# Transposing softmax probabilities by DMA instead of on TensorE, in one layer of a four-layer kernel

## The chip, the cores and the metric

The kernel runs on one core of a Trainium2 chip. The core has five engines that each run their own list of instructions: TensorE (PE in the profile; matmuls, with PEld for its weight loads), VectorE (DVE), ScalarE (ACT), GpSimd (POOL) and SyncE (SP, which here only issues DMAs). They meet through semaphores: an instruction adds to one when it is done, and another engine waits until it has reached a count. The metric is the device time of one execution in microseconds (us), the median of the runs.

## The reference, cut to what matters

Four layers follow one another on x of shape (8, 256, 32, 32): two multi-head attention layers, one attention layer with a single head, and a whitening and colouring with a second image. The change is in the third, for each of the 8 batches:

```python
h = _group_norm(x, gn_w, gn_b)                       # (256, 1024) per batch
hf = h.reshape(B, C, H * W)
q = jnp.einsum('oc,bcn->bno', qw, hf) + qb
k = jnp.einsum('oc,bcn->bno', kw, hf) + kb
v = jnp.einsum('oc,bcn->bno', vw, hf) + vb
w_ = jax.nn.softmax(jnp.einsum('bnc,bmc->bnm', q, k) * scale, axis=-1)   # 1024 x 1024
o = jnp.einsum('bnm,bmc->bnc', w_, v)
o = jnp.einsum('oc,bnc->bon', ow, o) + ob[None, :, None]
return x + o.reshape(B, C, H, W)
```

The scores come out with queries on the partitions, so that the softmax runs along a row; the product with v needs the probabilities with keys on the partitions. So each 1024 x 1024 matrix of probabilities is transposed.

## The kernel before, in words

The function `single_head_layer` (from L1058) writes out the program of each engine by hand. A matrix that needs more precision than f16 is held as two f16 halves, high and low (the rest), and a product is three matmuls: high x high, high x low, low x high. The product of wv and wo is made beforehand, so that v already holds the output projection.

A batch (`batch`, one on each engine) has eight steps, i = 0 to 7, one for each block of 128 queries; step 3 below means i = 3. In a step TensorE computes the scores of block i (`scores`, L1299, matmuls at L1309: twelve of 512 columns), then the step's items, and between the items it transposes the probabilities of the block before (`turn`, L1315, at L1321). One turn is 16 transposes of 128x128, eight of the high half into the PSUM tile t_ps0 and eight of the low half into t_ps1.

The items fill the steps after a fixed table (`STEP_ITEMS`), the turn standing between the two parts:

- step 0: v0, v1, turn, v2, v3 (L1256 to L1258)
- steps 1 and 2: out_before0 and out_before1, turn (the second half of the output of the batch before; L1276 to L1278, 24 matmuls each)
- step 3: k0, k1, turn, k2, k3 for the next batch (L1266 to L1268, six matmuls each)
- step 4: q0, q1, turn
- step 5: out0 (the first half of this batch's output), turn, gn0, gn1 (small matmuls for the next group norm, L1248)
- step 6: out1, turn
- step 7: q2, q3, turn

All items share two PSUM banks in turn, `item_ps`; an item may start when the one two places before it has been read (semaphore `item_free`). Of a v, k or q item ScalarE reads the high half (L1180, L1185), and then DVE makes the low half (L1370, L1376) and frees the bank; of an output item DVE adds it to X (L1383). Scores have two PSUM buffers, s_ps.

The softmax of block i runs on the other engines while TensorE goes on: DVE takes the maximum of each row (L1456), ScalarE the exponential with its sum (L1213), DVE the reciprocal (L1464, L1467), ScalarE scales (L1220) and casts to the high half prob_part0 (L1223), POOL subtracts to get the low half prob_part1 (L1163). After the turn ScalarE copies t_ps0 into probT (`take_turned`, L1199), and DVE copies t_ps1 (L1405). probT has a half for blocks 0 to 3, read by out, and one for blocks 4 to 7, read by out_before in the next batch. DVE also runs the links of the next group norm (`norm_coefficients`), some at each place marked `link` of steps 6 and 7.

Every engine runs its list in order. On ScalarE the exponential of a step stands ahead of that step's k, q or v parts, and the copy of the turn stands behind the cast and ahead of the second part's items (in step 4, ahead of the scaling). The first six batches run in a hardware loop of three rounds of two batches; the last two are written out. SP has no work in this layer before the change.

Of the kernel before, what the change touches and what calls it, by code (L numbers as in the profile page):

```python
# [14 lines left out]
F32 = mybir.dt.float32  # L15
# [6 lines left out]
P = 128  # L22
# [1035 lines left out]
def single_head_layer(nc, t):  # L1058
# [6 lines left out]
    with ExitStack() as ctx:  # L1065
        def sb(name, shape, dt):
            return ctx.enter_context(nc.sbuf_tensor(name, shape, dt))

        def sem(name):
            return ctx.enter_context(nc.semaphore(name))  # L1070
# [23 lines left out]
              "small": t["gn_small"]}  # L1094
        credit = sb("s_credit", [P, 9], F32)
# [3 lines left out]
        t_ps = [ctx.enter_context(nc.psum_tensor(f"t_ps{i}", [P, JB, P], F16)) for i in range(2)]  # L1099

# [21 lines left out]
        prob_low = sem("prob_low")  # L1122
        high_turned, low_turned = sem("high_turned"), sem("low_turned")
        high_taken = sem("high_taken")
        low_taken = sem("low_taken")
        bias_added = sem("bias_added")
# [10 lines left out]
        def step_count(n, i):  # L1137
            return n * BLOCKS + (i + 1)

        block = ctx.enter_context(nc.Block())  # L1140

        @block.gpsimd
        def _(pool):
            def split_h(n, k):
                pool.wait_ge(h_made, n * CB + (k + 1))
                nc.gpsimd.tensor_tensor(h_part[1][:, k, :], h_full[:, k, :], h_part[0][:, k, :],
                                        ALU.subtract).then_inc(h_split, 1)

            for k in range(CB):
                split_h(0, k)  # L1150

            for j in range(2):
                nc.gpsimd.memset(prob_part[1][j][:], 0.0).then_inc(zero_made, 1)
                nc.gpsimd.memset(probT[1][j][:], 0.0).then_inc(zero_made, 1)
                nc.gpsimd.memset(v_part[1][j][:], 0.0).then_inc(zero_made, 1)
            nc.gpsimd.memset(credit[:, 2:3], 0.0).then_inc(prob_low, 2)
            def batch(n, e):
                for i in range(BLOCKS):
                    if i in (1, 2) and not is_last_batch(n):
                        split_h(n + 1, i - 1)  # L1160
                    pool.wait_ge(prob_high, step_count(n, i))
                    pool.wait_ge(low_taken, step_count(n, i))
                    nc.gpsimd.tensor_tensor(prob_part[i % 2][1][:], prob[i % 2][:], prob_part[i % 2][0][:],  # L1163
                                            ALU.subtract).then_inc(prob_low, 1)

            with pool.Fori(0, B // 2 - 1) as it:
                for e in range(2):
                    batch(it * 2 + e, e)
            batch(B - 2, 0)
            batch(B - 1, 1)  # L1170

        @block.scalar
        def _(act):
# [19 lines left out]

            def take_turned(n, i):

                act.wait_ge(high_turned, n * BLOCKS + (i + 2))
                i = i % BLOCKS
                at = slice(i % Q_PER_HALF * P, (i % Q_PER_HALF + 1) * P)
                nc.scalar.copy(probT[i // Q_PER_HALF][0][:, :, at], t_ps[0][:]).then_inc(high_taken, 1)  # L1199

            for i in range(2):
                nc.scalar.activation(credit[:, 4 + i:5 + i], gmat[:, 0:1], ACT.Exp).then_inc(exp_done, 1)
            nc.scalar.copy(credit[:, 6:7], gmat[:, 0:1]).then_inc(high_taken, 1)
            for x, item in enumerate([("k", j) for j in range(4)] + [("q", j) for j in range(4)]):
                high_part(0, 0, item, x % 2, CB + x + 1, x + 1)
            act.wait_ge(zero_made, 6)

            def batch(n, e):
                for i in range(BLOCKS):
                    at = i % 2  # L1210
                    act.wait_ge(max_made, step_count(n, i))
                    act.wait_ge(prob_low, step_count(n, i))
                    nc.scalar.activation(prob[at][:], s_ps[at][:].rearrange("p h n -> p (h n)"), ACT.Exp,  # L1213
                                         scale=ATT_SCALE, bias=neg_max[:, at:at + 1],
                                         accum_out=row_sum[:, at:at + 1]).then_inc(exp_done, 1)
                    step_items(n, e, items_of(n, i, 0))
                    if i == Q_PER_HALF:
                        take_turned(n, i - 1)
                    act.wait_ge(inv_made, step_count(n, i))
                    nc.scalar.activation(prob[at][:], prob[at][:], ACT.Identity,  # L1220
                                         scale=inv_sum[:, at:at + 1]).then_inc(prob_made, 1)
                    act.wait_ge(prob_made, step_count(n, i))
                    nc.scalar.copy(prob_part[at][0][:], prob[at][:]).then_inc(prob_high, 1)  # L1223
                    if i != Q_PER_HALF:
                        take_turned(n, i - 1)
                    step_items(n, e, items_of(n, i, 1))
# [5 lines left out]
            batch(B - 1, 1)  # L1232
            take_turned(B, -1)

        @block.tensor
        def _(pe):
# [44 lines left out]
            def step_items(n, e, items):  # L1281
                for item in items:
                    what, j = item
                    if what == "gn":
                        emit_item(n + 2, e, item, item_place(n, item) % 2, item_count(n, item))
                        continue
                    if what in ("k", "q") and j == 0:
                        pe.wait_ge(h_split, n * CB + 2 * CB)
                    if what in ("out", "out_before") and j == 0:

                        through = step_count(n, Q_PER_HALF) + 1 if what == "out" else step_count(n, 0) + 1
                        pe.wait_ge(high_taken, through)
                        pe.wait_ge(low_taken, through)
                        if what == "out":
                            pe.wait_ge(item_free, item_count(n, ("v", 3)) + 2)
                    emit_item(n, e if what in ("v", "out") else 1 - e, item, item_place(n, item) % 2,
                              item_count(n, item))
# [16 lines left out]

            def turn(n, i):  # L1315

                pe.wait_ge(prob_low, n * BLOCKS + (i + 3))
                for j, (turned, taken) in enumerate(((high_turned, high_taken), (low_turned, low_taken))):
                    pe.wait_ge(taken, n * BLOCKS + (i + 2))
                    for jb in range(JB):  # L1320
                        last = nc.tensor.transpose(t_ps[j][:, jb, :], prob_part[i % 2][j][:, jb * P:(jb + 1) * P],  # L1321
                                                   ident16[:])
                    last.then_inc(turned, 1)


            for m in range(CB):
# [15 lines left out]
            pe.wait_ge(wov_split, 2)  # L1342
            pe.wait_ge(zero_made, 6)
            def batch(n, e):
                for i in range(BLOCKS):
                    scores(n, e, i)
                    step_items(n, e, items_of(n, i, 0))
                    turn(n, i - 1)
                    step_items(n, e, items_of(n, i, 1))
# [5 lines left out]
            batch(B - 1, 1)  # L1355
            turn(B, -1)
            pe.wait_ge(high_taken, B * BLOCKS + 2)
            pe.wait_ge(low_taken, B * BLOCKS + 2)
            for m in range(CB):
# [3 lines left out]
        def _(dve):  # L1363
# [36 lines left out]

            def take_turned(n, i):
                dve.wait_ge(low_turned, n * BLOCKS + (i + 2))
                i = i % BLOCKS
                at = slice(i % Q_PER_HALF * P, (i % Q_PER_HALF + 1) * P)
                nc.vector.tensor_copy(probT[i // Q_PER_HALF][1][:, :, at], t_ps[1][:]).then_inc(low_taken, 1)  # L1405

            def chain_of(n):
# [8 lines left out]
            nc.vector.memset(credit[:, 0:2], 0.0).then_inc(item_free, 2)  # L1416
            nc.vector.memset(credit[:, 3:4], 0.0).then_inc(low_taken, 1)
            dve.wait_ge(item_free, 2)
# [24 lines left out]
            dve.wait_ge(wov_split, 2)  # L1443
            dve.wait_ge(zero_made, 6)
            def batch(n, e):
                for i in range(BLOCKS):
# [21 lines left out]
                    link(4)  # L1468
                    take_turned(n, i - 1)
                    link(3)  # L1470
# [19 lines left out]
            batch(B - 1, 1)  # L1490
            take_turned(B, -1)
            for m in range(CB):
# [485 lines left out]
```

## Time and profile before

| | us |
|---|---|
| median of 3 runs | 2924.17 |
| the three runs | 2917.87, 2924.17, 2924.82 |
| the profiled execution | 2917.72 |
| its span, first to last instruction | 2915.7 |
| PE busy over the span | 2625.6 (90%) |
| DVE busy | 2034.8 (70%) |
| POOL busy | 1727.3 (59%) |
| ACT busy | 1689.0 (58%) |
| mean granted clock of PE | 0.967 |

The profile is of one execution. Its times are counted from the first instruction; the single-head layer's steps lie between about 2115 and 2686 us. A granted clock of 1.0 is 2.4 GHz, one of 0.5 is 1.2 GHz. The records of matmuls overlap, since a matmul starts while the one before it still drains, so the time a group takes is read from start to start. A row of the timeline stands for a run of like instructions; what it has in brackets is how long the engine was idle before it and what ended that.

### The profile page before, as it was taken

To read this page: it belongs to the slowest core of one execution; us is meant where nothing else is said; L and a number is where in the kernel's file an instruction comes from. 1 tells how busy PE (TensorE), PEld (TensorE's weight loads), DVE (VectorE), ACT (ScalarE), POOL (GpSimd) and SP (SyncE) were. 2 spreads that over 40 slices of the span, in tenths; PEclk is the share of its full clock that TensorE was granted. 3 is DMA by queue.
4 is the path that set the end of the run, shared out by engine and by line. 5 is a ranking of instruction groups with operands and counts; after the bars stand their busy time and mean duration, and the time that the engine had idled before them with its cause. 6 is when DMAs were issued, how large, how long until landed. Compare 5 with 4: busy or idle time off the path is not lost. (4 is left out here: it accounts for less than half of the span.)

```text
span 2915.7 us, 71090 instructions
## 1 busy us (share of the span) xinstructions
PE 2625.6 (90%) x26258; PEld 1404.1 (48%) x26258; DVE 2034.8 (70%) x2376; ACT 1689.0 (58%) x2956; POOL 1727.3 (59%) x1146
## 2 busy tenths in 40 slices
PE   3698999999999999999989999999699999996989
PEld 1244444444444444444444444444344555553986
DVE  6787887878778787887878878785355555653444
ACT  1366666666666666666666666667356556565202
POOL 3376777777677777777767777778623323322230
PEclk7799999999999999999999999999899999998999
DMA  4011111011110101111011110111000000001432
GB/s 166 23 24 24 35 29 28 23 24 24 29 40 23 24 23 24 43 26 24 24 24 35 28 30 23 24 24 38 1 1 2 1 1 1 1 1 35 109 89 115
DMA packets 76686, 92.10 MB, mean 32 GB/s; under 512 B 14528, under 2 KB 47296, under 8 KB 75968
## 3 DMA queue, kind: packets, MB, share of 16 engines
q1 hardware_dynamic: 76352, 87.37, 11.4%
q8 instruction: 244, 4.00, 0.6%
q14 instruction: 90, 0.74, 0.1%
HBM read 28.33 MB, written 8.39 MB: 13 GB/s over the span
## 5 line engine op out<-in xcount | busy, mean ns | idle before, releaser
L437 POOL TENSOR_TENSOR pair_sum<-probs 128x1024 f32<-128x1024 f32 x512 | 1212.4, 2368 | 552.1 <-ACT probs L511 552.1
L511 ACT ACTIVATE probs<-ring_ps 128x512 f32<-128x512 f32 x2048 | 1112.0, 601 | 600.1 <-PE ring_ps L704 595.8
L849 DVE TENSOR_REDUCE part_max<-quad_ps 128x4 f32<-128x2048 f32 x512 | 1169.4, 2284 | 225.0 <-PE quad_ps L694 220.1
L704 PE MATMUL ring_ps<-q_stack,k_stack 97*128 97x256 f16 x4096 | 642.7, 278 | 7.7 <-ACT probs L511 5.9
L716 PE MATMUL avs_ps<-probs,v_keys 128*32 128x256 f32 x8224 | 559.6, 390 | 2.2 <-POOL pair_sum L437 2.2
L704 PEld LDWEIGHTS ring_ps<-q_stack,k_stack 97*128 97x128 f16 x4096 | 306.3, 98 | 389.6 <-issue 221.5
L1163 POOL TENSOR_TENSOR prob_part<-prob,prob_part 128x1024 f16<-128x1024 f32 x64 | 136.1, 2126 | 384.6 <-ACT prob_part L1223 384.6
L694 PE MATMUL quad_ps<-k_high,q_high 32*128 32x512 f16 x2048 | 208.6, 397 | 132.6 <-DVE part_max L849 91.8
L721 PE MATMUL avs_ps<-pair_sum,ones 128*32 128x256 f32 x4112 | 319.7, 383 | 0.0
L716 PEld LDWEIGHTS avs_ps<-probs,v_keys 128*32 128x32 f32 x8224 | 216.5, 110 | 204.6 <-issue 103.8
L1309 PE MATMUL s_ps<-ks,qs 128*128 128x512 f16 x768 | 179.6, 384 | 13.6 <-DVE qs L1376 7.8
L694 PEld LDWEIGHTS quad_ps<-k_high,q_high 32*128 32x128 f16 x2048 | 51.8, 91 | 283.7 <-DVE part_max L849 187.7
L721 PEld LDWEIGHTS avs_ps<-pair_sum,ones 128*32 128x32 f32 x4112 | 135.0, 111 | 91.3 <-issue 4.9
L1220 ACT ACTIVATE prob<-prob,s_inv_sum 128x1024 f32<-128x1024 f32 x64 | 73.5, 1149 | 120.5 <-DVE s_inv_sum L1467 120.5
L1213 ACT ACTIVATE prob<-s_ps,s_neg_max 128x1024 f32<-128x1024 f32 x64 | 71.3, 1114 | 107.0 <-DVE s_neg_max L1459 107.0
L655 PE MATMUL ring_ps<-shared,W 128*128 128x512 f16 x256 | 99.8, 390 | 35.2 <-POOL shared L424 35.2
L1309 PEld LDWEIGHTS s_ps<-ks,qs 128*128 128x128 f16 x768 | 73.9, 100 | 95.1 <-issue 17.0
L881 DVE STREAM_TRANSPOSE turned_sum<-avs_sb 128x256 f32<-128x256 f32 x129 | 56.9, 441 | 89.3 <-ACT avs_sb L529 89.3
L529 ACT COPY avs_sb<-avs_ps 128x512 f32<-128x512 f32 x129 | 75.8, 588 | 66.0 <-PE avs_ps L721 66.0
L1276 PE MATMUL item_ps<-probT,vs 128*128 128x512 f16 x272 | 104.4, 384 | 0.8 <-ACT probT L1199 0.8
L1277 PE MATMUL item_ps<-probT,vs 128*128 128x512 f16 x272 | 104.2, 383 | 0.0
L1278 PE MATMUL item_ps<-probT,vs 128*128 128x512 f16 x272 | 104.1, 383 | 0.0
(249 smaller groups left out, 3631.0 us busy)
## 6 DMA issues: line engine op xcount, KB each, us to landing
q_stack<-q_high SPq DMA_DIRECT2D x256, 64.0 KB, 2.0
k_stack<-k_high SPq DMA_DIRECT2D x256, 64.0 KB, 2.0
style<-style_in SPq DMA_DIRECT2D x16, 1024.0 KB, 10.1
X<-x_in SPq DMA_DIRECT2D x8, 1024.0 KB, 15.6
q_stack<-q_low SPq DMA_DIRECT2D x128, 64.0 KB, 2.0
k_stack<-k_low SPq DMA_DIRECT2D x128, 64.0 KB, 2.0
out<-X SPq DMA_DIRECT2D x8, 1024.0 KB, 4.0
probs<-w_in SPq DMA_DIRECT2D x2, 1024.0 KB, 8.7
```

Source lines behind the costliest of these rows:

```text
L437: nc.gpsimd.tensor_tensor(pair_sum[step % 2][:], probs_of[:, :, 0:QUARTER], probs_of[:, :, QUARTER:2 * QUARTER], ALU.add).then_inc(add_don ...
L511: nc.scalar.activation(probs[step % 4][:, g, :], bank_of(s, step, g, is_last(u)), ACT.Exp, scale=HEAD_SCALE).then_inc(act_free, 1)
L694: last = nc.tensor.matmul(quad_ps[:, g, :], q_high[s][at, i * P:(i + 1) * P], k_high[s][at, half * HALF:(half + 1) * HALF], start=True, st ...
L704: last = nc.tensor.matmul(out[:, kb * QUARTER:(kb + 1) * QUARTER], k_stack[s][0:MAX_ROW + 1, g, j * P:(j + 1) * P], q_stack[s][0:MAX_ROW + ...
L716: nc.tensor.matmul(avs_ps[at, 0:QUARTER], v_keys[s][:, 2 * pair + kb, at], probs[step % 4][:, g, kb * QUARTER:(kb + 1) * QUARTER], start=( ...
L721: last = nc.tensor.matmul(avs_ps[g * D:(g + 1) * D, QUARTER:2 * QUARTER], ones[:], pair_sum[step % 2][:, g, :], start=False, stop=(pair == ...
L849: nc.vector.reduce_max(part_max[:, :, i, half], quad_ps[:], AX.X).then_inc(quad_free, 1)
L1163: nc.gpsimd.tensor_tensor(prob_part[i % 2][1][:], prob[i % 2][:], prob_part[i % 2][0][:], ALU.subtract).then_inc(prob_low, 1)
L1276: nc.tensor.matmul(out, v1, p1, start=(jb == 0), stop=False)
L1277: nc.tensor.matmul(out, v1, p2, start=False, stop=False)
L1278: last = nc.tensor.matmul(out, v2, p1, start=False, stop=(jb == JB - 1))
L1309: last = nc.tensor.matmul(s_ps[i % 2][:, half, :], q_part[e][qx][:, k, at], k_part[e][kx][:, k, half * HALF:(half + 1) * HALF], start=(k = ...
```

## The change

The turns of TensorE, the two copies and the two PSUM tiles t_ps are taken out. In their place SP issues two transposing DMAs in each step, from prob_part straight into probT: the high half when ScalarE has cast it, the low half when POOL has made it. Each adds 16 to a semaphore when it has landed; there is one for each half and each of the two prob_part buffers (even and odd steps). SP waits, before it overwrites a half of probT, until the outputs that read it are done (steps 0 and 4).

What waits now: ScalarE, before its cast of step i, for the high transpose of step i - 2 (same buffer); POOL, before its subtraction, for the low transpose of step i - 2; TensorE, before out and out_before, for all transposes of the half that it reads. Two of POOL's six zeroing instructions at the start and the first turn of zeros are dropped.

```diff
+        def turned_count(n, i):
+            return n * (16 * BLOCKS // 2) + 16 * (i // 2 + 2)
+
+        @block.sync
+        def _(sp):
+            def turn(n, i):
+
+                half = i // Q_PER_HALF
+                at = slice(i % Q_PER_HALF * P, (i % Q_PER_HALF + 1) * P)
+                if i == 0:
+                    sp.wait_ge(item_full, item_count(n, ("out", 1)) - ITEMS)
+                if i == Q_PER_HALF:
+                    sp.wait_ge(item_full, item_count(n, ("out_before", 1)))
+                sp.wait_ge(prob_high, step_count(n, i))
+                sp.dma_start_transpose(probT[half][0][:, :, at], prob_part[i % 2][0][:]).then_inc(high_turned[i % 2], 16)
+                sp.wait_ge(prob_low, step_count(n, i) + 2)
+                sp.dma_start_transpose(probT[half][1][:, :, at], prob_part[i % 2][1][:]).then_inc(low_turned[i % 2], 16)
...
             for j in range(2):
-                nc.gpsimd.memset(prob_part[1][j][:], 0.0).then_inc(zero_made, 1)
                 nc.gpsimd.memset(probT[1][j][:], 0.0).then_inc(zero_made, 1)
...
                     pool.wait_ge(prob_high, step_count(n, i))
-                    pool.wait_ge(low_taken, step_count(n, i))
+                    if i >= 2:
+                        pool.wait_ge(low_turned[i % 2], turned_count(n, i - 2))
+                    else:
+                        pool.wait_ge(low_turned[i % 2], n * (16 * BLOCKS // 2) + 16)
...
-            def take_turned(n, i):
-
-                act.wait_ge(high_turned, n * BLOCKS + (i + 2))
-                i = i % BLOCKS
-                at = slice(i % Q_PER_HALF * P, (i % Q_PER_HALF + 1) * P)
-                nc.scalar.copy(probT[i // Q_PER_HALF][0][:, :, at], t_ps[0][:]).then_inc(high_taken, 1)
...
                     act.wait_ge(prob_made, step_count(n, i))
+                    if i >= 2:
+                        act.wait_ge(high_turned[at], turned_count(n, i - 2))
+                    else:
+                        act.wait_ge(high_turned[at], n * (16 * BLOCKS // 2) + 16)
                     nc.scalar.copy(prob_part[at][0][:], prob[at][:]).then_inc(prob_high, 1)
-                    if i != Q_PER_HALF:
-                        take_turned(n, i - 1)
...
-                        through = step_count(n, Q_PER_HALF) + 1 if what == "out" else step_count(n, 0) + 1
-                        pe.wait_ge(high_taken, through)
-                        pe.wait_ge(low_taken, through)
+                        for x in range(2):
+                            through = turned_count(n, 2 + x) if what == "out" else n * (16 * BLOCKS // 2) + 16
+                            pe.wait_ge(high_turned[x], through)
+                            pe.wait_ge(low_turned[x], through)
...
-            def turn(n, i):
-
-                pe.wait_ge(prob_low, n * BLOCKS + (i + 3))
-                for j, (turned, taken) in enumerate(((high_turned, high_taken), (low_turned, low_taken))):
-                    pe.wait_ge(taken, n * BLOCKS + (i + 2))
-                    for jb in range(JB):
-                        last = nc.tensor.transpose(t_ps[j][:, jb, :], prob_part[i % 2][j][:, jb * P:(jb + 1) * P],
-                                                   ident16[:])
-                    last.then_inc(turned, 1)
...
                     scores(n, e, i)
                     step_items(n, e, items_of(n, i, 0))
-                    turn(n, i - 1)
                     step_items(n, e, items_of(n, i, 1))
...
                     link(4)
-                    take_turned(n, i - 1)
                     link(3)
```

## Rows read from the trace of the kernel before

**Rows 1.** Windows: the layer's steps; busy us (instructions) PE, PEld, DVE, ACT, POOL, clock, DMA
```profile
2115.55:2670.70 555.15, 521.91 (x3322) 281.49 (x3323) 309.83 (x732) 324.06 (x409) 165.54 (x78) 0.98 0.00 1
```

**Rows 2.** Groups by line in this layer; count | busy us, mean ns | idle before
```profile
L1321 PE MATMUL t_ps<-ident,prob_part 128*128 128x128 f16 x1040 | 70.1, 221 | 11.3 <-POOL prob_part L1163 11.3
L1199 ACT COPY probT<-t_ps 128x1024 f16<-128x1024 f16 x65 | 65.4, 1006 | 2.4 <-PE t_ps L1321 2.4
L1405 DVE COPY probT<-t_ps 128x1024 f16<-128x1024 f16 x65 | 44.0, 677 | 5.8 <-PE t_ps L1321 5.8
```

**Rows 3.** TensorE's timeline over the second batch; start us, us, engine, line
```profile
2187.52 2.76 PE L1309 MATMUL s_ps<-ks,qs 128*128 128x512 f16 x12 [1.27 <-DVE qs L1376]
...
2194.22 0.28 PE L1256 MATMUL item_ps<-wov_part,hs_part 128*128 128x256 f16 x1 [0.29 <-DVE vs L1370]
...
2221.07 0.39 PE L1266 MATMUL item_ps<-hs_part,wqk_part 128*128 128x512 f16 x1 [0.62 <-DVE ks L1376]
...
2223.67 2.75 PE L1309 MATMUL s_ps<-ks,qs 128*128 128x512 f16 x12
...
2226.53 0.39 PE L1266 MATMUL item_ps<-hs_part,wqk_part 128*128 128x512 f16 x1
...
2229.13 1.06 PE L1321 MATMUL t_ps<-ident,prob_part 128*128 128x128 f16 x16
2230.03 2.75 PE L1309 MATMUL s_ps<-ks,qs 128*128 128x512 f16 x12
2232.76 0.39 PE L1276 MATMUL item_ps<-probT,vs 128*128 128x512 f16 x1
...
2238.84 0.57 PE L1248 MATMUL item_ps<-s_gstat,gmat 128*128 128x12 f32 x4
2239.26 2.75 PE L1309 MATMUL s_ps<-ks,qs 128*128 128x512 f16 x12
...
2247.92 2.75 PE L1309 MATMUL s_ps<-ks,qs 128*128 128x512 f16 x12
...
2257.57 4.45 PE L1309 MATMUL s_ps<-ks,qs 128*128 128x512 f16 x12 [3.05 <-issue]
```

**Rows 4.** Timeline of ScalarE and DVE in the same batch, steps 4 to 7
```profile
2224.10 1.01 ACT L1199 COPY probT<-t_ps 128x1024 f16<-128x1024 f16 x1
...
2225.00 1.27 ACT L1185 ACTIVATE ks<-item_ps,vec 128x512 f16<-128x512 f32 x2
...
2238.14 0.69 DVE L1383 SCALAR_TENSOR_TENSOR X<-item_ps,X 128x512 f32 x1 [0.36 <-PE item_ps L1278]
...
2249.54 0.68 DVE L1405 COPY probT<-t_ps 128x1024 f16<-128x1024 f16 x1
2250.14 0.15 DVE L98 TENSOR_TENSOR gn_small<-gn_small 128x2 f32<-128x2 f32 x1
```

**Rows 5.** Windows around two batch ends, columns as rows 1; a third end, TensorE's timeline
```profile
2254.00:2262.00 8.00, 4.95 (x24) 2.10 (x22) 3.64 (x15) 3.91 (x5) 2.12 (x1) 0.79 0.02 4
2186.00:2194.00 8.00, 6.66 (x57) 4.41 (x54) 5.52 (x18) 5.79 (x8) 2.12 (x1) 1.00 0.01 2
...
2397.25 4.45 PE L1309 MATMUL s_ps<-ks,qs 128*128 128x512 f16 x12 [2.71 <-issue]
```

**Rows 6.** Timeline: POOL's low half in step 3 and at the end; the last output
```profile
2224.27 2.12 POOL L1163 TENSOR_TENSOR prob_part<-prob,prob_part 128x1024 f16<-128x1024 f32 x1 [5.21 <-ACT prob_part L1223]
...
2667.06 2.12 POOL L1163 TENSOR_TENSOR prob_part<-prob,prob_part 128x1024 f16<-128x1024 f32 x1 [3.45 <-ACT prob_part L1223]
...
2671.96 0.58 PE L1276 MATMUL item_ps<-probT,vs 128*128 128x512 f16 x1 [0.83 <-ACT probT L1199]
```

**Rows 7.** DMA issues (count, KB, us to landing); the window with style loads (last: GB/s)
```profile
q_stack<-neg_max SPq DMA_DIRECT2D x32, 8.0 KB, 1.8
...
q_stack<-q_high SPq DMA_DIRECT2D x256, 64.0 KB, 2.0
...
2690.00:2708.00 18.00, 10.09 (x37) 8.29 (x38) 7.71 (x6) 7.42 (x14) 1.09 (x1) 0.68 1.19 294
```

More of the change, by code:

```diff
@@ L1094, in single_head_layer @@
               "small": t["gn_small"]}
-        credit = sb("s_credit", [P, 9], F32)
+        credit = sb("s_credit", [P, 13], F32)
         s_ps = [ctx.enter_context(nc.psum_tensor(f"s_ps{i}", [P, IH, HALF], F32)) for i in range(2)]
         item_ps = ctx.enter_context(nc.psum_tensor("item_ps", [P, 2, HALF], F32))
-        t_ps = [ctx.enter_context(nc.psum_tensor(f"t_ps{i}", [P, JB, P], F16)) for i in range(2)]
         w_copied = sem("s_w_copied")
@@ L1122, in single_head_layer @@
         prob_low = sem("prob_low")
-        high_turned, low_turned = sem("high_turned"), sem("low_turned")
-        high_taken = sem("high_taken")
-        low_taken = sem("low_taken")
+        high_turned = [sem(f"high_turned{i}") for i in range(2)]
+        low_turned = [sem(f"low_turned{i}") for i in range(2)]
         bias_added = sem("bias_added")
@@ L1138, in step_count @@
             return n * BLOCKS + (i + 1)
+        def turned_count(n, i):
+            return n * (16 * BLOCKS // 2) + 16 * (i // 2 + 2)
         block = ctx.enter_context(nc.Block())
+        @block.sync
[11 more added lines that the diff above has]
+                sp.dma_start_transpose(probT[half][1][:, :, at], prob_part[i % 2][1][:]).then_inc(low_turned[i % 2], 16)
+            sp.wait_ge(zero_made, 4)
+            for n in range(B):
+                for i in range(BLOCKS):
+                    turn(n, i)
+            for i in range(2):
+                sp.wait_ge(high_turned[i], turned_count(B - 1, BLOCKS - 2 + i))
+                sp.wait_ge(low_turned[i], turned_count(B - 1, BLOCKS - 2 + i))
         @block.gpsimd
@@ L1152, in _ @@
             for j in range(2):
-                nc.gpsimd.memset(prob_part[1][j][:], 0.0).then_inc(zero_made, 1)
                 nc.gpsimd.memset(probT[1][j][:], 0.0).then_inc(zero_made, 1)
+                nc.gpsimd.memset(credit[:, 9 + j:10 + j], 0.0).then_inc(low_turned[j], 16)
+                nc.gpsimd.memset(credit[:, 11 + j:12 + j], 0.0).then_inc(high_turned[j], 16)
                 nc.gpsimd.memset(v_part[1][j][:], 0.0).then_inc(zero_made, 1)
@@ L1192, in step_items @@
                                   item_count(n, item), split_count(n, item))
-            def take_turned(n, i):
-                act.wait_ge(high_turned, n * BLOCKS + (i + 2))
-                i = i % BLOCKS
-                at = slice(i % Q_PER_HALF * P, (i % Q_PER_HALF + 1) * P)
-                nc.scalar.copy(probT[i // Q_PER_HALF][0][:, :, at], t_ps[0][:]).then_inc(high_taken, 1)
             for i in range(2):
                 nc.scalar.activation(credit[:, 4 + i:5 + i], gmat[:, 0:1], ACT.Exp).then_inc(exp_done, 1)
-            nc.scalar.copy(credit[:, 6:7], gmat[:, 0:1]).then_inc(high_taken, 1)
             for x, item in enumerate([("k", j) for j in range(4)] + [("q", j) for j in range(4)]):
                 high_part(0, 0, item, x % 2, CB + x + 1, x + 1)
-            act.wait_ge(zero_made, 6)
+            act.wait_ge(zero_made, 4)
             def batch(n, e):
@@ L1216, in batch @@
                     step_items(n, e, items_of(n, i, 0))
-                    if i == Q_PER_HALF:
-                        take_turned(n, i - 1)
                     act.wait_ge(inv_made, step_count(n, i))
@@ L1232, in _ @@
             batch(B - 1, 1)
-            take_turned(B, -1)
         @block.tensor
@@ L1342, in _ @@
             pe.wait_ge(wov_split, 2)
-            pe.wait_ge(zero_made, 6)
+            pe.wait_ge(zero_made, 4)
             def batch(n, e):
@@ L1355, in _ @@
             batch(B - 1, 1)
-            turn(B, -1)
-            pe.wait_ge(high_taken, B * BLOCKS + 2)
-            pe.wait_ge(low_taken, B * BLOCKS + 2)
+            for x in range(2):
+                pe.wait_ge(high_turned[x], turned_count(B - 1, BLOCKS - 2 + x))
+                pe.wait_ge(low_turned[x], turned_count(B - 1, BLOCKS - 2 + x))
             for m in range(CB):
@@ L1399, in step_items @@
                         low_part(e if what == "v" else 1 - e, item, bank, split_count(n, item))
[L1401 to L1405, printed above, removed]
             def chain_of(n):
@@ L1416, in _ @@
             nc.vector.memset(credit[:, 0:2], 0.0).then_inc(item_free, 2)
-            nc.vector.memset(credit[:, 3:4], 0.0).then_inc(low_taken, 1)
             dve.wait_ge(item_free, 2)
@@ L1443, in _ @@
             dve.wait_ge(wov_split, 2)
-            dve.wait_ge(zero_made, 6)
+            dve.wait_ge(zero_made, 4)
             def batch(n, e):
@@ L1468, in batch @@
                     link(4)
-                    take_turned(n, i - 1)
                     link(3)
@@ L1490, in _ @@
             batch(B - 1, 1)
-            take_turned(B, -1)
             for m in range(CB):
```

## The prediction

> **What bounds the kernel now.** I read the page first: TensorE is busy in most of the span, and of the three stages only the single-head layer is touched, so I turned to its own stretch. Between its first scores and its last turn TensorE is busy for 522 of 555 us at a granted clock of 0.98 [rows 1]; DVE, ScalarE and POOL are busy 310, 324 and 166 us there. This stage is TensorE's. The groups by line then say how much of it the change can take: 1040 transposes in 65 turns, and 65 copies each on ScalarE and DVE [rows 2]. Last I read TensorE's timeline over one whole batch (eight steps, "step 3" being i = 3), to see at which steps TensorE really has no gap, for a turn also fills time in which TensorE would wait anyway [rows 3].
>
> **What a turn costs.** It starts at 2229.13 and the next scores at 2230.03: 0.90 us of TensorE [rows 3]. All 65 of them would be 58.5 us. What each of the eight steps of a batch gives back, from the waits around its turn:
>
> - Steps 1 and 2 are scores, 24 output matmuls, turn, with no wait in between: the whole 0.90 each, 1.80.
> - Step 3: k2 starts at 2221.07 after 0.62 us of waiting for DVE's low part of k0 [rows 3]. That comes from the chain scores, maximum, exponential, k0 high, k0 low, and does not hang on the turn. Without the turn TensorE waits 1.5 us instead: gain 0. Step 0 is the same: v2 waits 0.29 for DVE, gain 0.
> - Step 4: the turn's 0.90 goes. Also q0 starts at 2226.53, although the twelve scores from 2223.67 (0.216 us each) are issued by 2226.26: it waits for k2, whose high part on ScalarE (2225.00) stands behind the removed copy (2224.10) [rows 3, 4]. That copy gone, the 0.27 goes too: 1.17.
> - Step 5: gn1 needs the bank of out0, which DVE's add frees at 2238.14 + 0.69 = 2238.83; the four small matmuls run from 2238.84 to the scores at 2239.26 [rows 3, 4]. Without the turn gn0 moves ahead, but gn1 still waits for the add: about 0.27.
> - Steps 6 and 7: step 6 has no wait and gives 0.90, but step 7 ends in a wait for DVE's low part of q3 (1.27 us before the scores at 2187.52). What DVE does between the output's add of step 6 and that low part sets the end of both; only DVE's copy leaves it (start 2249.54, 0.68 long, next instruction 0.60 later) [rows 3, 4]. Together 0.60.
>
> That is 3.84 us a batch, 26.9 in the seven full ones. The last batch has no k and q; steps 1 and 2 give 1.80 there. At its end the last low half is made at 2667.06 + 2.12 = 2669.18 and the last output starts at 2671.96 [rows 6]: 2.78 us, in whose place comes a DMA of about 3.6 (below) and 0.1: minus 0.9. Two batches end at a loop end, where TensorE takes 3.05 us from its last instruction to the scores at 2257.57 and 2.71 at the other [rows 3, 5]; step 7, from 2247.92, is 9.65 long there. With q3 ending about 5.4 after the scores' start plus that 3.05 it would be 8.45: 1.2 for step 7 beside the 0.90 of step 6, 1.5 more than counted, twice: 3.0.
>
> **What it costs.** First the clock. At 2187.52 TensorE had idled 1.27 us, its granted clock stayed 1.00, and the twelve scores took 2.76; at 2257.57 and 2397.25 it had idled 3.05 and 2.71, the clock went to 1.2 GHz for some of the stretch (0.79 in the mean), and they took 4.45 [rows 3, 5]. Without the turn the idle time before step 0 becomes 1.27 + 1.06 and 0.3 more (TensorE is 0.9 earlier, the chain 0.6), some 2.6 us, at all seven batch ends, far nearer to 2.71 than to 1.27. Five of them are not slowed now: 5 x 1.69 = 8.5 us.
>
> Second the DMAs: 64 steps x 2 transposes of 128x1024 f16 (256 KB), all on SP's queue, which has nothing else here (the stretch shows a DMA share of 0.00 [rows 1]). No row shows a transposing DMA. Latency: the 8 KB copy lands 1.8 us after its issue, the 64 KB one after 2.0 [rows 7]. Throughput: by the diff's shapes one transpose has 128 rows x 8 column blocks, 1024 runs of 256 B. The later load of the style image (runs of 128 f32, 512 B, by the layout of style_in) goes at 294 GB/s [rows 7], 1.74 ns a run, 1.8 us for 1024 of them. The near end is the bytes at that rate, 0.9 us; the far end is four 64 KB copies one after the other, 8 us. I take the runs: 1.8 us in the queue, 3.6 from issue to landing, since short runs are what a transpose shares with that row.
>
> The Trainium skill ("DMA: Bandwidth & Descriptors", Latency and other measured facts) gives transposing DMAs 261 GB/s on one kernel, 1.0 us for 256 KB; by it they land after 2.8 and the tail costs 0.8 less. No row here shows that.
>
> What hides 3.6 us: the low half of step 3 is ready at 2224.27 + 2.12 = 2226.39 and out0 of step 5 starts at 2232.76 [rows 3, 6], 6.4 us, of which step 4 gives up 1.17: 5.2 remain. The high half is issued 2.1 us before the low one and is through the queue by then. The other reader, out_before at step 1, has more. The new waits: ScalarE waits for the high transpose of step i-2 before its cast (behind it stand POOL's low half and the k parts that TensorE needs), POOL for the low one (behind it the next batch's split). Each was issued two steps, some 15 us, earlier, so they cost nothing unless the queue is the bound. SP's waits for the outputs of half a batch before are met steps earlier. POOL's dropped zeroing at the start and the dropped first turn lie before the first step's wait for DVE: nothing.
>
> **Sum.** 26.9 + 1.8 - 0.9 + 3.0 - 8.5 = 22.3 us off. The profiled execution took 2917.7 (span 2915.7 and 2.0 around it): 2895. The three runs shown lie at 2917.9, 2924.2 and 2924.8, so the median stands 6.5 above the profiled one; from it I would get 2902. I say 2898.
>
> **Rivals.**
> *The queue is the bound (slower).* If a transpose holds the queue q us, the stage becomes 12 us to the first half, 128 q, and 2 to land, against 556 now: 128 q - 542. It decides from q = 4.2 (half of a step). At q = 5 the time is 3015, at 8, the far end, about 3400. For it: nothing in the trace shows this kind of DMA, and its runs are half as long as the style load's. Against: q would have to be over twice what the runs give.
> A rule speaks for it. The Trainium skill ("VectorE: DVE Perf Modes", The three transpose paths) has 1309 ns for one 128x128 by the DMA crossbar against 390 on TensorE; were eight of these to follow one another, q would be 10.5 and the time about 3720. No row here shows the one or the other; as 1.8 us already go to a copy of 8 KB [rows 7], most of such a figure can be latency paid once, so I give it little.
> *The landing shows before out0 (no change).* With a free queue but a landing later than 5.2 us, each microsecond more is waited in each of eight batches: 8 us. At 8 us after issue the gain is gone: 2896 to 2918. For it: 5.2 leaves 1.6 over my 3.6. Against: both short copies land in 2.0.
> *All of it counts.* If the waits of steps 0, 3, 5 and 7 shrink with the turns, 65 x 0.90 comes off: 2859. Against it are the waits in the rows, which start from the scores.
>
> **How the numbers follow.** Forecast 0.55 (its own range 2884 to 2910), queue-bound 0.22, the crossbar figure 0.05, late landing 0.13, all of it 0.05. Within 0.3% (9 us, about what separates the runs shown) counts as no change. Faster: 0.53 + 0.05 + 0.04 = 0.62; same 0.02 + 0.08 = 0.10; slower 0.28. The range, 2884 to 3040, leaves out the gain of everything, q over 5.2 (half of that case) and the crossbar figure, 0.2 together.
>
> **What would show it.** Right: steps 1 and 2 each 0.90 shorter from scores to scores; step 3 as long as before, with TensorE idle 1.5 before k2; step 4, 6.36 long now, near 5.2; twelve scores in about 4.45 after every batch end; transposes landing in under 5 us, SP's queue idle between steps. Wrong: output matmuls that wait for a DMA, ScalarE waiting before its cast, a DMA that takes 4 us of the queue, or a clock that stays up over the 2.6 us.

## The result, and the profile after

The changed kernel takes 2889.72 us (median of 4 runs, 2885.57 to 2891.79), the kernel before beside it 2921.80 (4 runs, 2917.87 to 2924.82). The ratio is 0.9881, 95% interval 0.9869 to 0.9893: 1.2% faster. The profiled execution took 2891.79, its span 2890.1. The forecast was 2898, range 2884 to 3040.

The page's first part, busy time by engine of the changed kernel:

```profile
PE 2571.9 (89%) x25218; PEld 1347.3 (47%) x25218; DVE 1989.6 (69%) x2310; ACT 1630.0 (56%) x2890; POOL 1726.3 (60%) x1148
```

TensorE has lost 53.7 us of work and 1040 instructions, but the span lost only 25.6. The windows of the layer from the first scores to the last block's low half, and of about six batches within it (columns as in [rows 1]):

```profile
2118.31:2645.00 526.69, 466.85 (x2284) 226.03 (x2284) 268.67 (x668) 265.41 (x344) 164.27 (x78) 0.97 0.34 63
...
2195.88:2576.00 380.12, 346.09 (x1686) 166.26 (x1684) 203.15 (x494) 193.47 (x253) 123.15 (x58) 0.98 0.34 64
```

TensorE was busy 94% of this stretch before [rows 1], and 89% now. The DMA share went from 0.00 to 0.34. The DMA issues tell the rest of the new work (count, median us to landing):

```profile
probT<-prob_part SPq DMA_TRANSPOSE x128, 3.1
```

TensorE's timeline over the second batch answers [rows 3]; the last three rows are two later batch ends and the last output of the layer:

```profile
2186.54 2.76 PE L1329 MATMUL s_ps<-ks,qs 128*128 128x512 f16 x12 [2.96 <-DVE qs L1384]
2193.25 0.28 PE L1275 MATMUL item_ps<-wov_part,hs_part 128*128 128x256 f16 x1 [1.33 <-DVE vs L1378]
2195.88 2.75 PE L1329 MATMUL s_ps<-ks,qs 128*128 128x512 f16 x12
2203.65 2.75 PE L1329 MATMUL s_ps<-ks,qs 128*128 128x512 f16 x12
2211.42 2.75 PE L1329 MATMUL s_ps<-ks,qs 128*128 128x512 f16 x12
2218.28 0.39 PE L1285 MATMUL item_ps<-hs_part,wqk_part 128*128 128x512 f16 x1 [1.52 <-DVE ks L1384]
2220.88 2.75 PE L1329 MATMUL s_ps<-ks,qs 128*128 128x512 f16 x12
2226.06 2.75 PE L1329 MATMUL s_ps<-ks,qs 128*128 128x512 f16 x12
2234.78 0.39 PE L1267 MATMUL item_ps<-s_gstat,gmat 128*128 128x12 f32 x2 [0.66 <-DVE X L1391]
2235.02 2.75 PE L1329 MATMUL s_ps<-ks,qs 128*128 128x512 f16 x12
2242.79 2.75 PE L1329 MATMUL s_ps<-ks,qs 128*128 128x512 f16 x12
2251.10 2.76 PE L1329 MATMUL s_ps<-ks,qs 128*128 128x512 f16 x12 [2.96 <-DVE qs L1384]
...
2315.65 5.30 PE L1329 MATMUL s_ps<-ks,qs 128*128 128x512 f16 x12 [2.96 <-DVE qs L1384]
...
2382.75 4.45 PE L1329 MATMUL s_ps<-ks,qs 128*128 128x512 f16 x12 [2.96 <-DVE qs L1384]
...
2649.70 0.58 PE L1295 MATMUL item_ps<-probT,vs 128*128 128x512 f16 x1 [10.86 <-DMA probT<-prob_part]
```

The removed work reappears as idle time in brackets: before v2 0.29 became 1.33, before k2 0.62 became 1.52, before gn1 0 became 0.66, before step 0 1.27 became 2.96. Read from scores to scores, the steps of a batch that no clock change and no loop end disturbs are:

| step | before | after | forecast of the change | measured |
|---|---|---|---|---|
| 0 | 9.33 | 9.34 | 0 | 0.01 |
| 1 | 8.70 | 7.77 | -0.90 | -0.93 |
| 2 | 8.66 | 7.77 | -0.90 | -0.89 |
| 3 | 9.46 | 9.46 | 0 | 0 |
| 4 | 6.36 | 5.18 | -1.17 | -1.18 |
| 5 | 9.23 | 8.96 | -0.27 | -0.27 |
| 6 and 7 | 16.54 | 16.08 | -0.60 | -0.46 |
| batch | 68.28 | 64.56 | -3.84 | -3.72 |

And the whole ledger, from the two profiled executions:

| part | forecast | measured |
|---|---|---|
| seven full batches | -26.9 | 7 x -3.72 = -26.0 |
| two loop ends (step 7: 9.65 and 9.32, now 8.31) | -3.0 | -3.2 |
| clock at the batch ends | +8.5 | +5.1 |
| last batch, its clock fall aside | -0.9 | -2.5 |
| differences of single steps | | +0.3 |
| first scores to the next layer | -22.3 | -26.4 |
| this layer's start, to the first scores | 0 | -3.2 |
| the whitening and colouring after it | | -2.0 |
| the two layers ahead of it | | +5.9 |
| span | -22.3 | -25.6 |

The terms are rounded, and so add up to within 0.1. The last three rows ahead of the span hold code that the change leaves alone or hardly touches. The two layers ahead end at 2085.07 in the only trace of the kernel before, and at 2088 to 2095 in the others; what sets that is open. The whitening and colouring takes from 223 to 227 us in the traces of all kernels, so that its 2.0 can't be put down to the change.

### The profile page after: what moved, and what is told of

Same layout as the page of the kernel before. It is cut to its first block and busy times, and to the rows that moved or that the text cites. A ratio compares the mean times of both kernels' runs of the same rounds, so it can differ in the third digit from the quotient of the medians.

```text
span 2890.1 us, 69049 instructions
## 1 busy us (share of the span) xinstructions
PE 2571.9 (89%) x25218; PEld 1347.3 (47%) x25218; DVE 1989.6 (69%) x2310; ACT 1630.0 (56%) x2890; POOL 1726.3 (60%) x1148
## 2 busy tenths in 40 slices
DMA packets 211832, 125.31 MB, mean 43 GB/s; under 512 B 149696, under 2 KB 182464, under 8 KB 211136
## 5 line engine op out<-in xcount | busy, mean ns | idle before, releaser
L1329 PE MATMUL s_ps<-ks,qs 128*128 128x512 f16 x768 | 184.5, 392 | 22.3 <-DVE qs L1384 22.2
L1295 PE MATMUL item_ps<-probT,vs 128*128 128x512 f16 x272 | 104.7, 385 | 16.3 <-DMA probT<-prob_part 16.3
L1391 DVE SCALAR_TENSOR_TENSOR X<-item_ps,X 128x512 f32 (+1 forms) x34 | 23.5, 692 | 123.1 <-PE item_ps L1297 123.1
L1296 PE MATMUL item_ps<-probT,vs 128*128 128x512 f16 x272 | 104.4, 384 | 0.0
```

The costliest lines, as they stand in the source:

```text
L1295: nc.tensor.matmul(out, v1, p1, start=(jb == 0), stop=False)
L1296: nc.tensor.matmul(out, v1, p2, start=False, stop=False)
L1329: last = nc.tensor.matmul(s_ps[i % 2][:, half, :], q_part[e][qx][:, k, at], k_part[e][kx][:, k, half * HALF:(half + 1) * HALF], start=(k = ...
```

## Experiments

Each kernel is the changed one with the edits shown.

**TensorE keeps its work, the copies go.** The 16 transposes of a turn are put back into each step, on a constant tile, with no wait and no copy.

```diff
                     step_items(n, e, items_of(n, i, 0))
+                    for j in range(2):
+                        for jb in range(JB):
+                            nc.tensor.transpose(t_ps[j][:, jb, :], ident16[:], ident16[:])
                     step_items(n, e, items_of(n, i, 1))
```

> The changed kernel with TensorE's sixteen transposes put back at their old place, of a constant tile, with no wait and no copy behind them (their result is not used). Theory (the waits that stay decide): steps 1, 2 and 6 go from 7.77 to 8.66 us, step 4 from 5.18 to 6.08, step 5 from 8.96 to 9.23, step 7 falls to about 7.4, steps 0 and 3 stay at 9.34 and 9.46: 67.5 a batch against 64.56 in the changed kernel and 68.2 before. With 0.9 us less idle time before step 0 the clock does not fall at any batch end: about 2904 us in all. Rival (the copies on ScalarE and DVE were what counted): a batch stays near 64.6, about 2885. Rival (every transpose counts in full): 71.8 a batch, about 2940.

One run: 2912.26 us, the kernel before beside it 2925.22. A batch takes 67.54, so the copies' going is worth 68.28 - 67.54 = 0.74 and TensorE's own time 2.98 of the 3.72. The copies' part lies where the rows of before put it: step 4 is 6.07 instead of 6.36, step 5 9.08 instead of 9.23, step 7 7.60 instead of 7.88. The total was expected at 2904. That sum had left out the two loop ends (step 7 of 9.14 and 8.53, together 2.5 more) and the last batch (5.0 more than in the changed kernel, its clock fall aside). One loop end bears on the clock (TensorE's timeline, the scores of step 0):

```profile
2256.13 2.76 PE L1331 MATMUL s_ps<-ks,qs 128*128 128x512 f16 x12 [2.89 <-issue]
```

TensorE had been idle for 2.89 us and its clock stayed up, where after 3.05 and 2.71 it had fallen before [rows 3, 5].

**No DMA at all.**

```diff
-            sp.wait_ge(zero_made, 4)
-            for n in range(B):
-                for i in range(BLOCKS):
-                    turn(n, i)
...
-                        act.wait_ge(high_turned[at], turned_count(n, i - 2))
...
-                            pe.wait_ge(high_turned[x], through)
-                            pe.wait_ge(low_turned[x], through)
```

> The changed kernel without the transposing DMAs and without every wait on them: the output products read zeros. Theory (the DMAs are hidden in the full batches): the undisturbed batch stays 64.56 us within 0.1; only the last batch, where TensorE waited 16 us for DMAs, gets shorter, by some 10 to 16 us, and the layer's start may move by a few us since POOL zeroes two more tiles: about 2875 to 2882. Rival (the DMAs take something from the engines, by their traffic or by a wait not seen): the batches shrink too, by 0.3 us or more each.

The kernel leaves the transposes out, so that the output products read zeros. One run: 2870.97. A full batch is 65.0, no shorter than with the DMAs: seven steps are the same and step 5 is 0.44 longer. The trace shows what lengthens it; here are POOL and DVE in step 5 of the second batch, first in this kernel and then in the changed one:

```profile
2230.88 2.13 POOL L1163 TENSOR_TENSOR prob_part<-prob,prob_part 128x1024 f16<-128x1024 f32 x1 [7.34 <-ACT prob_part L1213]
2231.00 2.03 DVE L59 TENSOR_TENSOR s_gstat<-s_gstat 128x8 f32<-128x8 f32 x1
```

```profile
2231.07 0.17 DVE L59 TENSOR_TENSOR s_gstat<-s_gstat 128x8 f32<-128x8 f32 x1
2231.09 2.14 POOL L1191 TENSOR_TENSOR prob_part<-prob,prob_part 128x1024 f16<-128x1024 f32 x1 [7.49 <-ACT prob_part L1245]
```

POOL's subtraction starts 0.12 ahead of a tiny DVE instruction here, and 0.02 behind it there. The tiny one takes 2.03 in place of 0.17 and ends with the subtraction, in all seven batches, and the output's add that gn1 waits for comes behind it on DVE. The changed kernel has this in one batch, whose step 5 is 9.28 in place of 8.96. Without it the batch here would be the changed kernel's 64.56. The last batch falls from 82.16 to 62.00, more than the 10 to 16 expected, since TensorE's timeline there has no wait for the transposes left:

```profile
2612.34 2.76 PE L1293 MATMUL s_ps<-ks,qs 128*128 128x512 f16 x12 [0.16 <-ACT prob L1205]
2620.12 2.75 PE L1293 MATMUL s_ps<-ks,qs 128*128 128x512 f16 x12
```

With the DMAs TensorE waits there twice, 5.45 and 10.86 us. That isn't all the DMA's price, since without its waits the outputs don't wait for the softmax either. In seven batches of eight, then, landing and waits of the transposes cost nothing, and the outputs wait for them only where no k and q fill the time.

**How much the queue holds.** Each transpose twice, then four times, the others into spare tiles (k is 1, then 3):

```diff
+                for x in range(j * k, (j + 1) * k):
+                    sp.wait_ge(spare_turned[x], 16 * (n * BLOCKS + i))
+                    sp.dma_start_transpose(spare[x][:], prob_part[i % 2][j][:]).then_inc(spare_turned[x], 16)
                 sp.dma_start_transpose(probT[half][0][:, :, at], ...
```

> The changed kernel with every transpose issued twice, the first time into a spare tile. Theory (a transpose costs the queue no more than the 1.23 us that SP takes to issue it): four a step are 4.9 us, the low half of step 3 lands 4.6 us after it is made, under the 5.2 at hand, so the batches stay at 64.6 and only the last one grows, by 2 to 5 us: about 2893. Rival (a transpose holds the queue 1.8 us, as forecast from the runs of 256 B): 7.2 a step, low lands 6.3 or more after it is made, 1 us or more a batch: 2899 or more. Rival (2 us or more): the queue is the bound, a batch over 66.

> The changed kernel with every transpose issued four times, three times of it into spare tiles: eight a step. Theory (1.23 us of SP's queue each): 9.86 us a step, the queue is the bound, a batch takes 78.9 and the whole about 2990. Rival (1.8 us each in the DMA engines): 115 a batch, about 3280. Rival (transposes overlap and SP's 1.23 is mostly waiting): no change in the full batches, under 2900.

One run each: 2889.97 and 3117.26. With twice as many, a batch takes 64.8 to 64.9. The queue isn't the bound, but the landing begins to show: step 5 is 0.3 longer, as out0 starts that much later. The low half of step 3 is issued at 2224.05 in the second batch and lands 3.2 later, at 2227.27, 5.1 after POOL has made it; out0 starts 0.33 after the landing, in every batch:

```profile
2224.05 1.33 SPq L1165 DMA_TRANSPOSE probT<-prob_part  x1
2227.60 0.39 PE L1306 MATMUL item_ps<-probT,vs 128*128 128x512 f16 x1 [0.19 <-issue]
```

In the changed kernel the landing is 1.96 ahead of out0. With four times as many, a batch takes 92.0 to 92.5, over the 78.9 of the one theory and under the 115 of the other. Windows over several batches, of the doubled kernel and then of the other (columns as in [rows 1]):

```profile
2194.47:2574.15 379.68, 341.53 (x1694) 164.46 (x1691) 206.01 (x499) 196.55 (x257) 125.27 (x59) 1.00 0.69 129
```

```profile
2300.00:2850.00 550.00, 369.60 (x1691) 171.61 (x1688) 193.35 (x472) 197.73 (x256) 123.86 (x59) 0.84 0.98 182
```

The share of the DMA engines gives the price of one transpose in all three kernels. By the pages each of the 128 transposes adds 1056 packets under 512 B ((149696 - 14528) / 128), in the trace 1024 of 256 B and 32 of 4 B. The windows hold 97152, 196758 and 403151 of them, so 92.0, 186.3 and 381.8 transposes (the changed kernel's window is the second one above). Their queue's packets took 33.7, 69.3 and 98.1% of the 16 engines' time: 0.337 x 380.12 / 92.0 = 1.39 us, and likewise 1.41 and 1.41. The theory had used SP's row instead, 1.23 us for one:

```profile
2257.82 1.34 SPq L1165 DMA_TRANSPOSE probT<-prob_part  x1
2259.25 4.03 SPq L1150 DMA_TRANSPOSE spare<-prob_part  x3
2263.33 1.33 SPq L1162 DMA_TRANSPOSE probT<-prob_part  x1
2264.76 4.04 SPq L1150 DMA_TRANSPOSE spare<-prob_part  x3
```

These rows of the fourfold kernel's queue follow one another with at most 0.1 us between, four in 5.5 us. 64 x 1.41 makes 90 of the 92 us of a batch. So the rival of a bound queue is a real mechanism. It isn't reached with four transposes in a step (5.6 us of 8.1) and is with eight (11.3); the changed kernel's two take 2.8.

**The clock at the batch ends.** Ten matmuls of 512 columns, with results that nobody reads, in the idle time before step 0:

```diff
                     step_items(n, e, items_of(n, i, 1))
+                if not is_last_batch(n):
+                    for _ in range(10):
+                        nc.tensor.matmul(fill_ps[:], wqk_part[0][:, 0, 0:P], wqk_part[0][:, 0, :], start=True, stop=True)
```

> The changed kernel with ten matmuls of 512 columns on constant operands put behind step 7's items, into a bank that nothing reads: 2.2 us of work in the 2.9 us that TensorE idles before step 0. Theory (the idle time is what makes the clock fall): no fall at any of the seven batch ends, step 0 always 9.34 us, all other steps as they were: 8.5 us less than the changed kernel, about 2881, ratio to the kernel before about 0.986. Rival (the fall does not hang on this idle time, or the filler delays the scores): falls as before, 2890 or more.

Median 2889.23 (2885.30 to 2898.57), ratio to before 0.9872 (0.9856 to 0.9889): by the total, no gain over the changed kernel. The trace, which is of the slowest of the four runs, shows why that isn't the end of it. The filling leaves 0.81 us idle, and the scores take 2.76 at every batch end (TensorE's timeline):

```profile
2194.76 2.32 PE L1362 MATMUL fill_ps<-wqk_part 128*128 128x512 f16 x10
2197.89 2.76 PE L1331 MATMUL s_ps<-ks,qs 128*128 128x512 f16 x12 [0.81 <-DVE qs L1389]
```

Step 0 is 9.34 seven times, and the first scores to the next layer take 536.7 instead of 544.6: 7.9 off, 8.5 expected. This execution lost them at the layer's start, 34.6 us to the first scores instead of 27.3, as the next experiment explains; where the other three lost them no trace shows.

**The layer's start.** DVE's timeline there, and with it POOL's zeroing at whose end the cast ends, of the kernel before, the changed one and the one with filling matmuls:

```profile
2093.44 5.16 DVE L1428 CAST ident<-ident 128x128 f16<-128x128 f32 x1
2093.57 5.03 DVE L55 BATCH_NORM_STATS2 s_gstat<-X 128x6 f32<-128x512 f32 x4
2096.72 1.80 POOL L1155 MEMSET vs<- 128x2048 f16 x1
2098.67 0.17 DVE L59 TENSOR_TENSOR s_gstat<-s_gstat 128x8 f32<-128x8 f32 x1
```

```profile
2098.30 3.51 POOL L1177 MEMSET probT<- 128x4096 f16 x1
2099.36 2.52 DVE L1429 CAST ident<-ident 128x128 f16<-128x128 f32 x1
...
2101.99 0.17 DVE L59 TENSOR_TENSOR s_gstat<-s_gstat 128x8 f32<-128x8 f32 x1
```

```profile
2103.33 9.63 DVE L1434 CAST ident<-ident 128x128 f16<-128x128 f32 x1
...
2111.05 1.80 POOL L1182 MEMSET vs<- 128x2048 f16 x1
2112.79 0.09 POOL L1183 MEMSET s_credit<- 128x1 f32 x1
2113.04 0.17 DVE L59 TENSOR_TENSOR s_gstat<-s_gstat 128x8 f32<-128x8 f32 x1
```

One small cast takes 5.16, 2.52 and 9.63 us. Each time it ends within 0.1 us of the end of one of POOL's zeroing instructions, the third time of the whole row of them. So POOL was made to zero only after the cast, in the changed kernel and in the version with both edits of the next experiment:

```diff
                 split_h(0, k)
+            pool.wait_ge(w_split, 2)
             for j in range(2):
                 nc.gpsimd.memset(probT[1][j][:], 0.0).then_inc(zero_made, 1)
```

> The changed kernel with one more wait on POOL in the layer's prologue: it starts its zeroing of probT and v_part only when DVE has made ident16. Theory: DVE's small cast to ident16 is held until POOL's row of zeroing is interrupted (2.52 us in the changed kernel's trace, ending at POOL's credit writes; 5.16 in the kernel before, 9.63 in the trace with matmuls in the gap, ending at the end of POOL's row), so the 3.2 us that the prologue gave over the forecast are this wait's luck and no gift of the dropped first turn. Then the cast takes under 0.3 us, the prologue from the first norm of DVE to the first scores falls from 27.3 to about 25 and is the same in every run, the median goes from 2889.7 to about 2886 and the runs of it lie closer together than the 6 us of the changed kernel's. Rival (the cast waits for something else, as its operand or a landing, and POOL has nothing to do with it): the cast stays at 2.5 or more and the median at 2890. Rival 2 (the zeroing, now later, holds other DVE work): the cast is short and the prologue no shorter.

> Four banks for the items and q2, q3 brought forward to step 6, as in the version at 2829.5 us, with POOL's zeroing behind DVE's ident16. By the same theory the cast, 2.53 us in that version's trace, goes to under 0.3, and the time to about 2827; by the rival 2829.

```profile
2103.13 0.21 DVE L1430 CAST ident<-ident 128x128 f16<-128x128 f32 x1
2103.26 2.46 DVE L55 BATCH_NORM_STATS2 s_gstat<-X 128x6 f32<-128x512 f32 x4
2105.76 0.17 DVE L59 TENSOR_TENSOR s_gstat<-s_gstat 128x8 f32<-128x8 f32 x1
```

The cast is 0.21 long, so POOL's zeroing did hold it. The Trainium skill ("SBUF — State Buffer", Terms) has DVE and GpSimd contend for one port pair, which the winner holds for its whole instruction while the loser is blocked; the trace agrees that the loser stands still, and shows it standing for a row of nine instructions, 9.6 us.

But the second half of the theory falls. From the cast's start to the next step (L59) it is 2.63 us here and 2.63 in the changed kernel: four statistics of some 0.6 stand in between and need that time anyway. The start takes 27.67, no less than 27.31, as the second rival had it, though not for its reason. Only what goes over 2.63 is lost: 5.23 - 2.63 = 2.6 in the trace of before, and 9.71 - 2.63 = 7.1 in that of the filling. The median, 2886.36 (2879.36 to 2889.56; ratio 0.9862, 0.9843 to 0.9882), overlaps the changed kernel's, and its runs lie 10 us apart, not closer together; its trace has a clock fall at one batch end. The other version took 2826.48 (2826.36 to 2827.31; ratio 0.9665, 0.9649 to 0.9681) against 2829.49 without the wait; in their traces the layer itself differs by 0.4 us, and the rest lies ahead of it. That gain isn't shown to be this wait's.

**Can the idle time be used?** Four banks for the items instead of two, in the room that t_ps left; q2 and q3 in step 6 with out1 in step 7; and both. The counts and waits that follow from each edit are left out here:

```diff
+BANKS = 4
-        item_ps = ctx.enter_context(nc.psum_tensor("item_ps", [P, 2, HALF], F32))
+        item_ps = ctx.enter_context(nc.psum_tensor("item_ps", [P, BANKS, HALF], F32))
```

```diff
-    ((("out", 1),), ()),
     ((("q", 2), ("q", 3)), ()),
+    ((("out", 1),), ()),
```

> The changed kernel with the two PSUM banks that t_ps had given to the items: four in turn instead of two. Theory (the turns at steps 0, 3 and 5 covered waits for a bank, and these are open now): step 0 goes from 9.34 to 7.84 us, step 3 from 9.46 to 7.77, step 5 becomes 9.4 since out0 then waits 0.9 for the transpose of step 3: 61.8 a batch, 21 us off, about 2869. Rival (these waits are for the data that DVE makes, not for the bank): steps 0 and 3 stay.

> The changed kernel with q2 and q3 in step 6 and out1 in step 7, the other way round than now, so that the scores of the next batch do not wait for q3. Theory: steps 6 and 7 become 5.2 and 7.8 us (16.1 together now), step 0 9.8 instead of 9.34, no idle time of 2.9 at the batch end and so no fall of the clock there: 61.8 a batch, 21 + 8 us off, about 2861. Rival (DVE's links of the group norm, all in steps 6 and 7, become the bound): steps 6 and 7 together stay over 15, about 2880.

> Four banks and q2, q3 in step 6 together. Theory: the waits are separate, so the gains add: 59.0 us a batch (steps 7.8, 8.1, 7.8, 7.8, 5.2, 9.4, 5.2, 7.8), 42 us and 8 of clock off the changed kernel, about 2840, ratio to the kernel before about 0.972. Rival (the transposes' landing before out0 and out_before0 takes over as the bound): 61 to 62 a batch, about 2858.

| | median (runs) | ratio to before, 95% | batch | falls at 7 batch ends |
|---|---|---|---|---|
| four banks | 2861.70 (2856.77 to 2864.41) | 0.9781, 0.9765 to 0.9798 | 60.6 | 6 |
| q early | 2864.42 (2861.58 to 2868.31) | 0.9794, 0.9777 to 0.9810 | 61.5 to 62.0 | 0 |
| both | 2829.49 (2828.39 to 2830.34) | 0.9671, 0.9655 to 0.9687 | 57.5 | 0 |

Four banks take the waits of steps 0, 3 and 5, but leave the batch end (first fence, TensorE's timeline: 2.96 us idle, 4.45 for the scores). With q early TensorE goes from one batch into the next without a gap (second fence, the version with both):

```profile
2176.84 4.45 PE L1333 MATMUL s_ps<-ks,qs 128*128 128x512 f16 x12 [2.96 <-DVE qs L1388]
```

```profile
2178.24 2.75 PE L1333 MATMUL s_ps<-ks,qs 128*128 128x512 f16 x12
2186.07 2.75 PE L1333 MATMUL s_ps<-ks,qs 128*128 128x512 f16 x12
```

Together they save 60 us of the changed kernel's time, 7 more than 28 + 25. Four banks alone kept the falls (10.7 us in its trace, after 8.5), which go here, and a batch gains 7.1 where the two alone gain 4.0 and some 2.8. The steps are 7.83, 7.77, 7.77, 7.77, 5.18, 8.20, 5.18 and 7.77. The 0.9 that out0 was expected to wait for its transposes in both versions with four banks came to 0.2 or less. This version is 3.3% below the kernel before; the one with POOL's zeroing put off can't be told apart from it by the ratios. Its batch is 10.8 shorter than before, more than the eight turns of 0.90 (7.2), so that waits which the kernel before had too are gone as well. The other order of q and out1 wasn't tried on the kernel before: how much of its gain needs the transposes' going isn't shown.

## Why the prediction came out as it did

**The steps.** That a turn counts only where TensorE doesn't wait anyway holds step by step (first table), the waits of steps 0, 3 and 5 taking what the turns left. The case in which all 65 turns count fell with it: 2859 was forecast for that, and about as much came only with the four banks. Steps 6 and 7 gave 0.46 where 0.60 was summed. The loop ends gave 3.2 for 3.0.

**The step that failed: the clock at the batch ends.** The idle time before step 0 grew as forecast, and a little more, to 2.96 us for 2.6. But "at all seven batch ends" didn't hold: the clock fell at four. At two of them the scores took 5.30 and step 0 2.54 more; at the other two it was 4.45 and 1.69, as in the falls of before. 2 x 2.54 + 2 x 1.69 = 8.5, less the two falls of before, 3.4, is the 5.1 in place of 8.5. Other kernels with the same idle time, 2.8 to 3.0, had a fall at none (each transpose twice), one (zeroing late), four (no DMA), six (four banks) and all seven (each transpose four times) of the batch ends; with 0.81 or less, as with the filling matmuls or with q early, none fell. So the idle time is what lets the clock fall, but in these traces one of this length is one in which a fall may come, no more; as a term it was a range from no fall at all to seven, and the forecast took an end of it. What decides between a fall and none stays open.

**The DMAs.** 1.8 us of the queue were estimated and 1.39 measured, 3.6 to landing and 3.07 measured. The 1024 runs of 256 B that the estimate was built on are there as packets; the rate taken for them was too slow. By an estimate from the 261 GB/s that the Trainium skill ("DMA: Bandwidth & Descriptors", Latency and other measured facts) has for transposing DMAs, 256 KB would take 1.0 us; the engines' busy time gives 256 KB / 1.39 us = 189 GB/s, between that and the forecast. The 1309 ns that the Trainium skill has for one 128x128 ("VectorE: DVE Perf Modes", The three transpose paths) aren't paid once for each block: eight blocks land in 3.07 us altogether. So neither the queue (4.2 needed) nor the landing came to its point. The slack before out0, 5.2 in the forecast, is 5.0 in the changed kernel, and 0.33 of it go between landing and out0; with the transposes doubled it is just used up, and the landing shows by 0.3.

**The last batch.** 0.9 off were forecast, 2.5 came. From the last low half (2644.25 + 2.12) to the last output it is 3.33 us, 0.55 more than before where 0.9 were forecast. The rest lies in what comes ahead of it. Steps 1 and 2 gave 1.9, about as summed. The sum had left out step 6, which gave 0.9, and step 7, which from its scores to the next layer is 0.8 shorter in spite of the longer end. Steps 3 to 5 together took 1.1 more, in the wait before out0 (5.45 us), which the sum had also left out.

**What the sum left at nothing.** The layer's start gave 3.2 us. 2.6 of it is DVE's cast, held longer in the trace of before. In nine traces of kernels with the change and the zeroing at its old place the cast takes 2.5 eight times and 9.63 once; with one trace of the kernel before, its 5.16 may be the luck of that run, which isn't shown. In the layer itself the sum missed by 4.1 (26.4 off in place of 22.3), most of it the clock. What lies outside the layer's steps came to 0.7 only because -3.2, -2.0 and +5.9 cancel, which is luck.

The point, 2898, lies 8.3 over the median: 3.6 from the sum of the terms (2895.4 against 2891.8), 2.6 added to meet the median before, and 2.1 because the profiled run of the changed kernel lies above its own median.

## What to carry over

Take a piece of work off the busiest engine, and it is worth only what the next wait of that same step leaves of it: go through the steps one by one, and look at once for what could move into the idle time that appears. Here the change gave 32 us, and with two more banks and two items moved it was 95 below the kernel before that ran beside it. A DMA's price is best read from the share of the DMA engines over a window, divided by the count, since the issuing row shows less (1.23 us of the 1.39).

## What the runs showed of the hardware

A transposing DMA of 128x1024 f16 held the 16 DMA engines for 1.39 us, 1.41 with more of them in the queue, and landed after 3.07; matmuls that waited for it started 0.33 after the landing. POOL's zeroing in a row held a DVE cast of 0.21 us for up to 9.63, and its subtraction, started 0.12 us ahead, held a DVE instruction of 0.17 us for 2.03. And the same 2.96 us of idle TensorE, followed by the same work, brought a fall of the granted clock in one batch and none in the next, 2.76, 4.45 or 5.30 us for the same twelve matmuls.
